# Second attention of a two-layer model: two weighting passes with both parts of the values side by side, score factor in the weights, negated maxima

## The diff under test

Values: the high part and the low part of a head lie side by side in 32 of 128 columns (`both_parts`), and a second buffer (`high_part`) holds the high parts alone, copied by GpSimd. The high weights multiply `both_parts`, the low weights `high_part`: two matmuls in place of three. Four heads instead of eight fill the 128 columns, so the output bank is read twice a half, and the projection takes two groups, with each row of `w_out` held twice, once for each part; it is loaded by eight transfers. The factor 1/4 of the scores is put into the query weights of the projection stage, and the maxima are taken negated, so that they serve as the bias of the exponential without a multiplication.

```diff
--- before.py
+++ after.py
@@ -1089,6 +1089,8 @@
 H1, DH1 = 16, 16
 HALF = P // DH1
 HALVES = 2 * BATCH
+GROUP = P // (2 * DH1)
+GROUPS = H1 // GROUP
 
 
 PRODUCTS = [(0, 0), (0, 1), (1, 0), (1, 1), (0, 2), (2, 0), (1, 2), (2, 1)]
@@ -1100,12 +1102,16 @@
 
 
     def __init__(self, m):
-        self.w_qkv, self.w_out = m.sb("w_qkv", [P, DK, 3 * DM]), m.sb("w_out", [P, 2, DM])
+        self.w_qkv, self.w_out = m.sb("w_qkv", [P, DK, 3 * DM]), m.sb("w_out", [P, GROUPS, DM])
         self.qkv_loaded, self.out_loaded = m.sem("qkv_loaded"), m.sem("out_loaded")
 
     def start(self, sp, w_qkv, w_out):
         sp.dma_start(self.w_qkv[:, :, :], w_qkv.rearrange("(k p) n -> p k n", p=P)).then_inc(self.qkv_loaded, 16)
-        sp.dma_start(self.w_out[:, :, :], w_out.rearrange("(k p) n -> p k n", p=P)).then_inc(self.out_loaded, 16)
+        rows = w_out.rearrange("(g h d) n -> h d g n", g=GROUPS, d=DH1)
+        for h in range(GROUP):
+            for part in range(2):
+                at = (2 * h + part) * DH1
+                sp.dma_start(self.w_out[at:at + DH1, :, :], rows[h]).then_inc(self.out_loaded, 16)
 
 
 class Stacks:
@@ -1170,7 +1176,7 @@
 
         @block.tensor
         def _(pe):
-            pe.wait_ge(w_split, 1)
+            pe.wait_ge(w_split, 2)
             for b in range(BATCH):
                 for j in range(2):
                     if b:
@@ -1197,7 +1203,8 @@
                 act.copy(parts[:, n % 4, 1, :], rest[:, n % 3, :]).then_inc(second, 1)
 
             act.wait_ge(raw_loaded, 16)
-            act.copy(w[0][:, :, :], raw[:, :, :]).then_inc(w_high, 1)
+            act.activation(w[0][:, :, 0:DM], raw[:, :, 0:DM], ACT.Identity, scale=SCALE1).then_inc(w_high, 1)
+            act.copy(w[0][:, :, DM:], raw[:, :, DM:]).then_inc(w_high, 1)
             for b in range(BATCH):
                 for j in range(2):
                     act.wait_ge(proj_ready, PER_BATCH * b + j + 1)
@@ -1217,8 +1224,10 @@
 
         @block.vector
         def _(dve):
-            dve.wait_ge(w_high, 1)
-            dve.tensor_tensor(w[1][:, :, :], raw[:, :, :], f32(w[0][:, :, :]), ALU.subtract).then_inc(w_split, 1)
+            dve.wait_ge(w_high, 2)
+            dve.scalar_tensor_tensor(w[1][:, :, 0:DM], raw[:, :, 0:DM], SCALE1, f32(w[0][:, :, 0:DM]), ALU.mult,
+                                     ALU.subtract).then_inc(w_split, 1)
+            dve.tensor_tensor(w[1][:, :, DM:], raw[:, :, DM:], f32(w[0][:, :, DM:]), ALU.subtract).then_inc(w_split, 1)
 
             def third_part(n):
                 dve.wait_ge(second, n + 1)
@@ -1241,14 +1250,13 @@
     with ExitStack() as ctx:
         m = Memory(nc, ctx, "a1")
         qs, ks, stacks_loaded = stacks.qs, stacks.ks, stacks.loaded
-        GAP = BT * P + DH1
-        placed = tuple(m.sb(n, [P, HALF * GAP], F32R) for n in ("placed_hi", "placed_lo"))
+        GAP = BT * P + 2 * DH1
+        both_parts, high_part = (m.sb(n, [P, HALF * GAP], F32R) for n in ("both_parts", "high_part"))
         w_raw, w_loaded = loads.w_out, loads.out_loaded
-        w_pair = m.pair("w", [P, 2, DM])
+        w_pair = m.pair("w", [P, GROUPS, DM])
         probs = [m.sb(f"probs{i}", [P, CAUSAL]) for i in range(4)]
         pT = [m.pair(f"pT{i}", [P, CAUSAL]) for i in range(2)]
-        oT = m.pair("oT", [P, SEQ])
-        peak = m.sb("peak", [P, 4, BT])
+        oT = m.pair("oT", [P, 2, SEQ])
         shift = m.sb("shift", [P, 4, BT])
         total = m.sb("total", [P, 4, BT])
         inverse = m.sb("inverse", [P, 4, BT])
@@ -1258,8 +1266,8 @@
         proj_bank = m.ps("proj")
 
         w_high, w_split = m.sem("w_high"), m.sem("w_split")
-        zeroed, values_placed, placed_high = (m.sem(n) for n in ("zeroed", "values_placed", "placed_high"))
-        scores_ready, peaks, shift_ready = m.sem("scores_ready"), m.sem("peaks"), m.sem("shift_ready")
+        zeroed, values_placed, placed_high, high_copied = (m.sem(n) for n in ("zeroed", "values_placed", "placed_high", "high_copied"))
+        scores_ready, shift_ready = m.sem("scores_ready"), m.sem("shift_ready")
         exp_done, inverse_ready, probs_ready = m.sem("exp_done"), m.sem("inverse_ready"), m.sem("probs_ready")
         turn_ready, turn_high, turn_read = m.sem("turn_ready"), m.sem("turn_high"), m.sem("turn_read")
         weighed = m.sem("weighed")
@@ -1268,7 +1276,6 @@
 
         SCORE_TILES = [[(0, 0), (2, P)], [(1, 0)], [(3, 0)]]
         STAT = {0: 0, 2: 1, 1: 2, 3: 3}
-        STATS_OF_BANK = [(0, 2), (2, 3), (3, 4)]
         TURN_TILES = [[0], [1], [2, 3]]
         block = ctx.enter_context(nc.Block())
 
@@ -1280,9 +1287,17 @@
                 sp.wait_ge(stacks_loaded, 16 * STACK_DMAS * s - 16 * STACK_DMAS)
                 stacks.load(sp, s, stacks_loaded)
 
+        def placed_of(stack, group, part):
+
+            heads = stack[:, :].rearrange("p (h g) -> p h g", h=HALF)[:, group * GROUP:(group + 1) * GROUP, 0:BT * P]
+            return heads.rearrange("p h (k c) -> p h k c", k=BT)[:, :, :, part * DH1:(part + 1) * DH1]
+
+        def high_of(stack, group):
+            return placed_of(stack, group, 0)
+
         @block.gpsimd
         def _(pool):
-            for t in placed:
+            for t in (both_parts, high_part):
                 pool.memset(t[:, :].bitcast(F32), 0.0).then_inc(zeroed, 1)
 
             def normalize(s, u):
@@ -1296,9 +1311,20 @@
                         last = pool.tensor_scalar(rows, rows, by, 1.0, ALU.mult, ALU.mult)
                 last.then_inc(probs_ready, 1)
 
+            def copy_high(s, group):
+
+                pool.wait_ge(placed_high, 2 * s + group + 1)
+                pool.nop(nofuse=True)
+                to, src = high_of(high_part, group), high_of(both_parts, group)
+                pool.tensor_copy(to, src).then_inc(high_copied, 1)
+
             with pool.Fori(0, HALVES) as s:
                 for u in range(HALF):
                     normalize(s, u)
+                    if u == 0:
+                        copy_high(s, 0)
+                    if u == HALF // 2 + 1:
+                        copy_high(s, 1)
 
         @block.tensor
         def _(pe):
@@ -1322,16 +1348,19 @@
                 last.then_inc(turn_ready, 1)
 
             def weigh(w, k):
-                at = w * BT * P + k * P
-                return split_matmul(pe, out_bank[:, k * P:], both(placed, slice(None), slice(at, at + P)),
-                                    both(pT[w % 2], slice(None), slice(KEY_AT[k], KEY_AT[k] + (BT - k) * P)),
-                                    w == 0 and k == 0, w == HALF - 1 and k == BT - 1)
+                at = w // GROUP * GROUP * GAP + w % GROUP * BT * P + k * P
+                high, low = both(pT[w % 2], slice(None), slice(KEY_AT[k], KEY_AT[k] + (BT - k) * P))
+                pe.matmul(out_bank[:, k * P:], both_parts[:, at:at + P], high, start=w % GROUP == 0 and k == 0, stop=False)
+                return pe.matmul(out_bank[:, k * P:], high_part[:, at:at + P], low, start=False,
+                                 stop=w % GROUP == GROUP - 1 and k == BT - 1)
 
             def project(s, j):
 
                 for t in (2 * j, 2 * j + 1):
-                    last = split_matmul(pe, proj_bank[:, t % 2 * DM:(t % 2 + 1) * DM], both(oT, slice(None), slice(t * P, (t + 1) * P)),
-                                        tuple(x[:, bass.ds(s % 2, 1), :].rearrange("p a d -> p (a d)") for x in w_pair), True, True)
+                    for group in range(2):
+                        weights = tuple(x[:, bass.ds(s % 2 * 2 + group, 1), :].rearrange("p a d -> p (a d)") for x in w_pair)
+                        last = split_matmul(pe, proj_bank[:, t % 2 * DM:(t % 2 + 1) * DM],
+                                            both(oT, slice(None), group, slice(t * P, (t + 1) * P)), weights, group == 0, group == 1)
                 last.then_inc(proj_ready, 1)
 
             def slot(s, w, last=False):
@@ -1352,14 +1381,17 @@
                         pe.wait_ge(exp_done, 3 * (g + LEAD - 1) + bank + 1)
                         scores(s, u, bank)
                 if w == 0 and not first:
-                    pe.wait_ge(out_read, s)
+                    pe.wait_ge(out_read, 2 * s)
                     project(s - 1, 0)
                 if w == 1 and not first:
                     pe.wait_ge(proj_read, 2 * s - 1)
                     project(s - 1, 1)
                 pe.wait_ge(turn_read, 3 * g + 3)
-                if w % (HALF // 2) == 0:
-                    pe.wait_ge(values_placed, 2 * s + 1 + w // (HALF // 2))
+                if w % GROUP == 0:
+                    pe.wait_ge(values_placed, 2 * s + 1 + w // GROUP)
+                    pe.wait_ge(high_copied, 2 * s + 1 + w // GROUP)
+                if w == GROUP:
+                    pe.wait_ge(out_read, 2 * s + 1)
                 for k in range(BT):
                     done = weigh(w, k)
                 done.then_inc(weighed, 1)
@@ -1383,7 +1415,7 @@
                     slot(s, w)
             for w in range(HALF):
```

(49 more changed lines are left out.)

## The computation

```python
def _L1_attn_ref(x, w_qkv, w_out):
    b, s, _ = x.shape
    qkv = (x @ w_qkv).reshape(b, s, 3, HEADS, HEAD_DIM)      # HEADS = HEAD_DIM = 16
    q, k, v = (qkv[:, :, 0], qkv[:, :, 1], qkv[:, :, 2])
    q = q / jnp.sqrt(jnp.float32(HEAD_DIM))
    scores = jnp.einsum('bqhd,bkhd->bhqk', q, k)
    scores = jnp.where(causal_mask[None, None], scores, NEG)
    attn = jax.nn.softmax(scores, axis=-1)
    out = jnp.einsum('bhqk,bkhd->bqhd', attn, v).reshape(b, s, HIDDEN)
    return out @ w_out

x = x + _L0_attn_ref(_layernorm(x), ...)
x = x + _L0_ffn_ref(_layernorm(x), ...)
x = x + _L1_attn_ref(_layernorm(x), L1_attn_w_qkv, L1_attn_w_out)
x = x + _L1_ffn_ref(_layernorm(x), ...)
```

## The kernel as it stood

| | before |
|---|---|
| time, median of 3 | 1644.35 us (1640.96 to 1646.49) |
| profiled execution | 1644.5 us, its span 1642.5 us |
| busy in the whole span | PE 1368.1 us (83%), DVE 1078.6 us (66%), ACT 891.9 us (54%), POOL 545.9 us (33%) |
| busy from 1200 to 1240 us, inside the second attention | PE 36.14, DVE 36.36, ACT 30.53, POOL 17.73 of 40 us; granted clock 1.00 |

### Profiler output for the unedited kernel

One profiled execution on the slowest core, in us unless ns is written; L12 is line 12 of the kernel. 1 busy time (PEld: TensorE's weight loads), 2 busy tenths in 40 slices (PEclk: granted clock), 3 DMA queues, 4 the chain that ended last, 5 costly groups with the idle time before them and its releaser, 6 DMA issues. The chain is left out here.

```text
span 1642.5 us, 29847 instructions
## 1 busy us (share of the span) xinstructions
PE 1368.1 (83%) x9203; PEld 1211.1 (74%) x9235; DVE 1078.6 (66%) x2892; ACT 891.9 (54%) x2257; POOL 545.9 (33%) x766
## 2 busy tenths in 40 slices
PE   3899999999999999995899977599999995029970
PEld 3799989898989899984799976377777773018860
DVE  6576767676767777675455564598999984804433
ACT  5455556565656556554344445587777764415530
POOL 4132323132232323220566632344444440550016
PEclk9899999999999999997999997799999996559985
DMA  3000000000000000005100002844445307023324
GB/s 126 19 3 1 21 1 19 0 19 0 19 0 19 0 19 0 1 1 171 36 27 26 0 26 83 174 52 52 51 52 65 37 1 212 29 97 109 105 87 137
DMA packets 75036, 77.77 MB, mean 47 GB/s; under 512 B 6448, under 2 KB 71136, under 8 KB 74976
## 3 DMA queue, kind: packets, MB, share of 16 engines
q1 hardware_dynamic: 71136, 66.52, 17.5%
q0 software_dynamic: 3840, 10.49, 2.2%
HBM read 51.82 MB, written 25.17 MB: 47 GB/s over the span
## 5 line engine op out<-in xcount | busy, mean ns | idle before, releaser
L448 POOL TENSOR_TENSOR l0a_probs<-l0a_probs,a_inverse 128x128 f32<-128x128 f32 x64 | 25.6, 400 | 513.1 <-DVE a_inverse L755 513.1
L657 ACT ACTIVATE l0a_probs<-a_score,a_shift 128x128 f32<-128x128 f32 (+3 forms) x256 | 134.2, 526 | 70.1 <-DVE a_shift L750 64.2
L1397 ACT ACTIVATE a_probs<-a_score,a_shift 128x128 f32<-128x128 f32 (+3 forms) x256 | 134.4, 528 | 53.5 <-DVE a_shift L1466 53.5
L745 DVE CUSTOM_DVE_ANT_0 a_score<-a_score,l0c_causal_row 128x128 f32<-128x128 f32 (+3 forms) x256 | 123.3, 502 | 4.2 <-PE a_score L51 1.6
L1477 DVE TENSOR_TENSOR a_pT_lo<-a_turn,a_pT_hi 128x384 fp32r<-128x384 f32 (+1 forms) x192 | 111.9, 594 | 18.1 <-ACT a_pT_hi L1408 17.7
L763 DVE TENSOR_TENSOR a_pT_lo<-a_turn,a_pT_hi 128x384 fp32r<-128x384 f32 (+1 forms) x192 | 114.9, 599 | 13.5 <-ACT a_pT_hi L667 12.0
L1462 DVE TENSOR_REDUCE a_peak<-a_score 128x1 f32<-128x128 f32 (+3 forms) x256 | 118.7, 484 | 4.3 <-PE a_score L1311 4.3
L667 ACT CAST a_pT_hi<-a_turn 128x384 fp32r<-128x384 f32 (+1 forms) x192 | 97.3, 511 | 42.0 <-PE a_turn L538 41.2
L1296 POOL TENSOR_SCALAR a_probs<-a_probs,a_inverse 128x256 f32<-128x256 f32 (+2 forms) x192 | 109.9, 590 | 0.0
L450 POOL TENSOR_SCALAR l0a_probs<-l0a_probs,a_inverse 128x256 f32<-128x256 f32 (+2 forms) x192 | 109.4, 588 | 0.0
L1319 PE MATMUL a_turn<-all_ident,a_probs 128*128 128x128 f32 x640 | 105.0, 280 | 3.0 <-DVE a_pT_lo L1477 1.8
(11 more groups left out here) (285 smaller groups left out, 4965.4 us busy)
## 6 DMA issues: line engine op xcount, KB each, us to landing
l_qs<-qk_parts SPq DMA_DIRECT2D x56, 128.0 KB, 4.7
l_ks<-qk_parts SPq DMA_DIRECT2D x56, 128.0 KB, 9.0
slot_rows<-all_zero_row SPq DMA_DIRECT2D x1, 6144.0 KB, 19.5
qk_parts<-p_parts SPq DMA_DIRECT2D x16, 384.0 KB, 2.6
e_rows<-slot_rows SPq DMA_DIRECT2D x48, 128.0 KB, 2.0
slot_outs<-e_outs SPq DMA_DIRECT2D x48, 128.0 KB, 1.7
l1f_w_lo<-in_L_ffn_w_dram SPq DMA_DIRECT2D x4, 1408.0 KB, 11.5
all_x<-in_L_attn_x_dram SPq DMA_DIRECT2D x4, 512.0 KB, 5.6
```

What stands on the lines that cost most here:

```text
L657: last = act.activation(probs[u % 2][:, TRI[i]:TRI[i] + (i + 1) * P], score_bank[bank][:, col:col + (i + 1) * P], ACT.Exp, bias=shift[:, u ...
L745: last = dve.tensor_tensor_reduce(out=rows, in0=rows, in1=causal_row[:, SEQ - (i + 1) * P:], scale=1.0, scalar=LOWEST, op0=ALU.add, op1=AL ...
L1397: last = act.activation(probs[u % 4][:, TRI[i]:TRI[i] + (i + 1) * P], score_bank[bank][:, col:col + (i + 1) * P], ACT.Exp, bias=shift[:, u ...
```

## On the chip

Run time went down by 0.68%.

The changed kernel takes 1633.43 us (median of 4 runs, 1630.69 to 1635.22) against 1644.96 us before (median of 4): ratio 0.9932, 95% interval 0.9908 to 0.9957. It is 0.7% faster, 11.5 us where about 21 us were forecast.

What follows compares the result with a forecast made beforehand. The second attention was taken as bound by a TensorE-ScalarE ring, VectorE close second. Per half 4.0 - 1.6 - 0.5 + 0.8 = 2.7 us, 22 us in all, less about 1 us, gave 1623 us, range 1610 to 1636.

Steps and rivals of the forecast that it cites:

- The spared pass: Second attention, weighting: one of three equal passes goes, 1.96 / 3 = 0.65 us a head.
- a ring of TensorE and ScalarE: Second attention, one head step: weighting, turn, cast, exponential, score, next weighting; claimed to fit a step at 4.43 us.
- VectorE as the second limit: Second attention: VectorE 91% busy, a close second; three multiplications fewer a head, about 0.45 us after overlap.
- The doubled projection: Each half of the second attention: twelve more projection passes of 256 columns at 0.13 us, adding 1.6 us.
- The second reading of the bank: Fourth head of each half: a second output bank drain, VectorE subtraction and ScalarE cast, TensorE may wait; adds 0.5 us.
- The copy of the high values by GpSimd: Second attention: GpSimd's copy was claimed to go into idle time, with no cost counted.
- The moved reading at the end of a half: End of each half: moving the drain behind the first maximum gives back wait, about 0.8 us.
- The larger loads and the split scaling: Larger output weights and the split scaling at the start: claimed to take about 1 us off the gain.
- The strongest counter-case: Output bank drained twice and late value copy stall TensorE 3 us or more a half; near 1650 us; slower 0.03.

## Looking back

### Why the forecast had the direction right and twice the size

**The main cause.** The spared work, one of three weighting passes and three small multiplications a head, is worth 4.0 us in each of the repeating halves (eight heads of one batch), and 2.6 us of it is given back because the output bank has to be closed after four heads instead of eight: 1.24 us for a second reading of the bank, 1.35 us for twice the projection passes. With the reading of the output bank in the middle of a half left out, a half took 34.9 us instead of 36.1, and the kernel 1622.8 us; with half of the projection passes left out, 34.8 us and 1623.9 us; with both left out, 33.6 us and 1611.2 us, against 37.6 us and 1645 us of the kernel before. So the spared work is worth 2.1% of the time (ratio 0.9789), and 0.7% is left (0.9932).

**The spared pass (right).** The forecast took one of three weighting passes, 0.65 us, off a ring of TensorE and ScalarE: weighting, turn, cast, exponential, score. Undisturbed steps of the first half went from 4.19 to 3.54 us, exactly that. The forecast read the ring from a step of 4.43 us that lies just behind the end of a half, took it for the ordinary one and spread the gain evenly over the heads. In the repeating halves the plain steps took only 3.90 us before, held by VectorE, which had no idle time marked there, and went to 3.51 us, 0.39 us less. The forecast counted 0.5 us a head for the whole of both savings. Measured are 4.0 us a half with both prices away, and the moved reading of the bank costs 0.3 us in it, so 4.3 us for eight heads (worked out from two runs; no run leaves all three out). The term was right within a tenth, though the steps share it unevenly.

**VectorE as the second limit (right, and stronger than it was put).** The forecast said that the spared multiplications let the second limit fall nearly as far. With the multiplications alone put back into the changed kernel, it took 1656.9 us, ratio 1.0058 (1.0034 to 1.0081), slower than before: VectorE had no idle time marked in an ordinary step and held it at 3.95 us, so the spared pass bought nothing and the prices of the second group stayed. With the multiplications alone removed and three passes kept, the kernel took 1639.3 us, ratio 0.9967. In us a half: neither part of the change 37.6, without the multiplications 36.9, with two passes 38.6, with both 36.1. So the same multiplications are worth 0.7 us a half with three passes and 2.5 us with two: each part takes away the limit that the other meets. The forecast put them at 0.45 us of VectorE's time a head; by the starts of VectorE's instructions with and without them they take 0.76 us (0.35 for the one of 128x2 elements, 0.41 for the two of 128x1), of which 0.32 us falls into time that the changed kernel leaves free, so that the step grows by 0.44 us (3.51 to 3.95). The Trainium skill, in "Perfetto Trace Analysis", section "Optimizing Scalar/DVE Operations", puts the access overhead of one VectorE instruction on SBUF at about 60 ns of engine time and says that the profiled latency is about twice that. By the page's 60 ns three of them would take 0.18 us in all, an estimate; here the 128x1 rows last 0.15 us each, and the three take 0.76 us of the step. The measurement decides: put between a reduction and what follows it, each costs a little more than its row.

**The doubled projection (right within a fifth).** Forecast 1.6 us a half, by 0.13 us for a pass of 256 columns; leaving out twelve of 24 passes gave 1.35 us, 0.11 us a pass. They stand in TensorE's order between the last score and the weighting, and in the timeline of such a step ScalarE and VectorE stand idle for 2.2 and 2.4 us behind TensorE's wait and its passes. The Trainium skill, in "TensorE: Matmul & The Clock Gate", section "Wait — 56ns, not 53.3ns?", gives start to start N / 2.4 GHz + 2.5 ns for a warm array; for 256 columns that is an estimate of 0.109 us, and the trace, at the full granted clock, has 0.11 to 0.12 us between the starts of such passes, close to it.

**The second reading of the bank (the cost was mis-sized).** Forecast 0.5 us a half; measured 1.24 us. The forecast had the wait of TensorE in mind but priced it at less than the 0.69 us that VectorE's subtraction takes by itself. There is one output bank: the next group can't start until ScalarE has cast it and VectorE has subtracted, and VectorE gets to it only after an inversion and two maxima of scores. TensorE waits 1.07 us at that point of the timeline. With this reading left out that one step fell from 4.88 to 3.62 us and no other changed, so the steps after it do not catch up. What fits this is that a plain step of 3.54 us leaves VectorE 0.19 us and ScalarE 0.14 us idle; whether the kernel before, with its longer steps, would have covered such a stall was not run. The copy of the high values by GpSimd, which the forecast put at nothing, kept its place in that run and TensorE's step was short all the same: it costs nothing there.

**The moved reading at the end of a half (wrong in sign, and the largest miss).** The forecast expected about 0.8 us a half back from the wait at the end of a half. In the trace of the kernel before two engines wait there: VectorE 0.46 us for ScalarE's cast, and TensorE 0.82 us for VectorE's low part. The first wait did go, and step 7 fell from 5.35 to 3.62 us. But VectorE now reads the bank only after two maxima, and TensorE, which needs the result at once, waits 1.14 us; step 0 rose from 5.44 to 6.93 us. With this reading alone put back to its old place, the waits were 0.47 and 0.83 us again, a half took 35.85 us against 36.14, and the kernel the same 1633.5 us. Nothing was given back; it cost 0.3 us a half.

The sum, in us a half: forecast 4.0 - 1.6 - 0.5 + 0.8 = 2.7; measured 4.3 - 1.35 - 1.24 - 0.3 = 1.4, which is the 37.58 - 36.15 = 1.43 of the traces. Of the 1.3 us that are missing from the forecast, the moved reading took 1.1 and the second reading 0.7, while the savings and the projection came out 0.3 and 0.25 us better. The second attention as a whole became 13.3 us shorter: its start and its first half, which has no projection before it, gave 6.1 us, six halves 8.6 us, and its last half and end took 1.5 us back. The first microseconds are not at one clock: from 1064 to 1068 us the granted clock was 1.00 before and 0.50 after, so the 6.1 us are no clean measure of the change.

**The larger loads and the split scaling (small, and not resolved).** The forecast took about 1 us off. The conversion of the projection weights took 3.26 us before and 3.43 us after, first start to last end. The stretch from the first weight load to the second attention was 70.7 us before and 72.6 us after, but between 70.3 and 73.5 us in the kernels with the same loads, so the 1.9 us cannot be put down to the change.

**The strongest counter-case.** It named the right thing, a single output bank now read twice a half, but put the stalls at 3 us or more a half, with the doubled projection on top. Measured are 1.24 us for the second reading and 0.3 us for the moved one, about half of that, and no stall from the copy of the values. The 4.3 us saved therefore outweigh the 2.9 us of all prices.

### What to carry to other kernels

When four engines run in a ring that is nearly full on two of them, a saving on one engine alone can be worth nothing, and then only its prices are left; look for the second limit and remove both. Work that closes an accumulation (wait, read, cast, subtract, project) stood fully exposed here, with one bank (no run had a second one, so what that would save is open), so packing more columns into each head and thus closing twice as often is to be priced at the whole chain of waits, read from where it stands today, not at the duration of its longest instruction. A wait that is moved from one engine to the next is not removed: add up the two steps on both sides of it before counting a gain.

### What the runs showed beyond that

- A multiplication of 128x1 elements that depends on the reduction just ahead of it costs VectorE 0.20 us by the starts around it, though its row is 0.15 us; the reduction that writes the negated maximum itself costs practically the same as the plain one (512 wide: 681 ns against 692 ns; 256 wide: 415 ns against 407 ns).
- Delays at fixed places of this ring don't spread: in the repeating halves of the kernels with projection passes, the middle reading or the place of the last reading changed, only the steps at which the edit acted changed, and the others stayed within 0.02 us of the changed kernel. Two such savings added up to the hundredth: 36.14 - 1.35 - 1.24 = 33.55 us a half, and 33.55 us was measured with both.
